# Sorting rows of P in SBUF ahead of their transposes, and loading P and V apart

### What does this kernel compute?

```python
qkv = LN(x) @ qkv_w.T + qkv_b                      # 16 heads of 64
for i, o in enumerate(OFFSETS):                    # 0..32, 48, 64, 96, ..., 1536: 44 offsets
    qk = sum(q * shift(k, o))                      # per position and head
    lg = qk * inv * (1.0 + q @ scale_embed[i]) + pos_bias[i]     # NEG where pos < o
p = softmax(logits)                                # over the 44 offsets
out = sum(p[i] * shift(v, o)) * if_gain
gate = sigmoid(LN(x) @ gate_w.T + gate_b)
x = x + LN(out * gate @ out_w.T + out_b)
# W_real, W_imag (512 x 512) are unfolded from G1, G2
out_real = xr @ W_real.T - xi @ W_imag.T + bias_real   # xr, xi: halves of LN(x)
out_imag = xr @ W_imag.T + xi @ W_real.T + bias_imag
x = x + LN(concat(out_real, out_imag))
```

### What does the change do?

Ahead of the transposes of a unit, two copies inside SBUF (`p_sort`, 8 heads each) now turn its rows from heads innermost into keys innermost, in a new region PH; the transposes read contiguous 112-element rows from there. In the class stage one copy runs on VectorE and one on ScalarE, in the last stage both run on GpSimd. The raw rows have two buffers in place of three and are free after the copies. P (`raw_load`) and V (`v_load`) are loaded by separate calls, three units ahead, all on the SP queue; scatters of P from the class stage on go by the GpSimd queue. The gate weight is loaded in four parts, at steps 4, 6, 8 and 10 of the coarse stage, where it was one burst of four loads. The parts of the query weight are issued one place earlier, and the zero fills of the two images start two places later.

```diff
--- before.py
+++ after.py
@@ -362,7 +362,7 @@
     def evict(eng, dst, src, *waits):
         if eng == "scalar":
             return op("scalar", lambda e: e.copy(dst, src), *waits)
-        return op("vector", lambda e: e.tensor_copy(dst, src), *waits)
+        return op(eng, lambda e: e.tensor_copy(dst, src), *waits)
 
     def s_chunk(b, slot, c8, eng, mm):
         dst = sv(rs, slot * ROW + c8 * 8, [16, WK], [2, 4], [1, 2])
@@ -426,9 +426,9 @@
             k = n // 4
             if k < 8:
                 w_step(k)
-            if 2 <= k < 6:
-                wqt[k - 2] = w_part(rw1, "wq", k - 2, mm)
-            if k:
+            if 1 <= k < 5:
+                wqt[k - 1] = w_part(rw1, "wq", k - 1, mm)
+            if k >= 3:
                 zero_fill(mm)
         if chunk is k_chunk:
             lastk = mm
@@ -547,53 +547,62 @@
         rb = sv(smx, 32, [0, NS], [1, 16])
         pdone[v] = op("vector", lambda e: e.tensor_tensor(po, ti, rb, ALU.mult), rz, scat.get(v - 2))
 
-    def scatter(v):
+    def scatter(v, eng):
         P_ = PP[v % 2]
-        sem = f"sc{v % 2}"
+        sem = f"sc{eng[0]}{v % 2}"
         for k in range(2):
             c = 2 * v + k
-            dma("sync", sem, bass.AP(t["plimg"], c * SKEW + 256, [[32 * SKEW, 64], [1, 528]]),
+            dma(eng, sem, bass.AP(t["plimg"], c * SKEW + 256, [[32 * SKEW, 64], [1, 528]]),
                 P_[k * 64:(k + 1) * 64, 0:528], pdone[v], zl[0])
-            dma("sync", sem, bass.AP(t["plimg"], c * SKEW, [[32 * SKEW, 64], [1, 16]]),
+            dma(eng, sem, bass.AP(t["plimg"], c * SKEW, [[32 * SKEW, 64], [1, 16]]),
                 P_[k * 64:(k + 1) * 64, 528:544])
         for s0, n, p0, st in CGROUPS:
-            scat[v] = dma("sync", sem,
+            scat[v] = dma(eng, sem,
                           bass.AP(t["pcimg"], v * 128 * SKEW + p0 * 16, [[SKEW, 128], [st * 16, n], [1, 16]]),
                           P_[:, s0 * 16:(s0 + n) * 16].rearrange("p (s h) -> p s h", h=16))
 
 
 
     CF = 0
-    PR = [16384 + i * ROW for i in range(3)]
+    PR = [16384 + i * ROW for i in range(2)]
+    PH = 16384 + 2 * ROW
     VB = [16384 + 3 * ROW + i * 2048 for i in range(3)]
     PT = [rv, rs]
-    prfree, vbfree, ptfree = [None] * 3, [None] * 3, [None] * 2
-    blk, ptt = {}, {}
-
-    def unit_load(U, eng, *waits):
-        s, kind, idx = U % 3, "cl"[U // NU], U % NU
+    prfree, vbfree, ptfree, phfree = [()] * 2, [None] * 3, [None] * 2, [None] * 2
+    raw, vld, pcp, ptt = {}, {}, {}, {}
+
+    def raw_load(U, *waits):
+        s, kind, idx = U % 2, "cl"[U // NU], U % NU
         img = t["plimg"] if kind == "l" else t["pcimg"]
         for half in range(2):
-            lp = dma(eng, f"bp{kind}{s}", sv(rk, PR[s], [1, ROW], p0=half * 64, np_=64),
-                     bass.AP(img, (idx * 128 + half * 64) * SKEW, [[ROW, 64], [1, ROW]]), prfree[s], *waits)
+            raw[U] = dma("sync", f"bp{s}", sv(rk, PR[s], [1, ROW], p0=half * 64, np_=64),
+                         bass.AP(img, (idx * 128 + half * 64) * SKEW, [[ROW, 64], [1, ROW]]), *prfree[s], *waits)
+
+    def v_load(U):
+        s, kind, idx = U % 3, "cl"[U // NU], U % NU
         for half in range(2):
             if kind == "l":
                 src = bass.AP(t["vimg"], (HALO + idx * 128 + half * 64 - 48) * D, [[D, WK], [1, D]])
             else:
                 src = bass.AP(t["vimg"], (2 * idx + half) * D, [[32 * D, WK], [1, D]])
-            lv = dma(eng, f"bv{kind}{s}", sv(rk, VB[s] + half * 1024, [1, 1024], np_=WK), src, vbfree[s],
-                     *(vdone[tt] for tt in range(NG * 4)))
-        blk[U] = (lp, lv)
+            vld[U] = dma("sync", f"bv{s}", sv(rk, VB[s] + half * 1024, [1, 1024], np_=WK), src, vbfree[s],
+                         *(vdone[tt] for tt in range(NG * 4)))
+
+    def p_sort(U, hh, eng):
+
+        dst = sv(rk, PH + hh * 8 * WK, [WK, 8], [1, WK])
+        src = sv(rk, PR[U % 2] + hh * 8, [1, 8], [16, WK])
+        pcp[U, hh] = evict(eng, dst, src, raw[U], phfree[hh])
+        if hh == 1:
+            prfree[U % 2] = (pcp[U, 0], pcp[U, 1])
 
     def p_turn(U, hh, b, eng):
 
-        s = U % 3
         for h in range(8):
             tp = op("tensor", lambda e, h=h: e.transpose(
                 bass.AP(ph, b * 1024 + h * 128, [[8192, WK], [1, 128]]),
-                sv(rk, PR[s] + hh * 8 + h, [16, WK]), idb[:]), blk[U][0], bank[b], done=(h == 7))
-        if hh == 1:
-            prfree[s] = tp
+                sv(rk, PH + (hh * 8 + h) * WK, [1, WK]), idb[:]), pcp[U, hh], bank[b], done=(h == 7))
+        phfree[hh] = tp
         bank[b] = ptt[U, hh] = evict(eng, PT[U % 2][0:WK, hh * 1024:(hh + 1) * 1024],
                                      bass.AP(ph, b * 1024, [[8192, WK], [1, 1024]]), tp, ptfree[U % 2])
 
@@ -609,7 +618,7 @@
                         sv(rk, VB[s] + half * 1024 + h * 64, [1, 64], np_=WK),
                         PT[U % 2][0:WK, h * 128 + half * 64:h * 128 + half * 64 + 64],
                         start=True, stop=True, tile_position=(0, r * 64)),
-                        ptt[U, 0], ptt[U, 1], blk[U][1], bank[b], bank[b + 1], done=(hp == 7 and r == 1))
+                        ptt[U, 0], ptt[U, 1], vld[U], bank[b], bank[b + 1], done=(hp == 7 and r == 1))
         vbfree[s] = ptfree[U % 2] = mm
         return mm
 
@@ -617,6 +626,10 @@
         b = qk_pair()
         p_turn(U, 0, b, "scalar")
         p_turn(U, 1, b + 1, "vector")
+
+    def class_sort(U):
+        p_sort(U, 0, "vector")
+        p_sort(U, 1, "scalar")
 
     cpart = {}
 
@@ -682,7 +695,7 @@
     wbig, wo_ = rw0, rq
     vwork = [(tt, half) for tt in range(NG * 4) for half in range(2)]
 
-    bank_v = [None]
+    bank_v, y01free = [None], []
 
     def v_next(n):
         for _ in range(n):
@@ -690,7 +703,7 @@
                 tt, half = vwork.pop(0)
                 mm = v_chunk(tt, half, "scalar")
                 if (tt, half) == (7, 1):
-                    wgt.update(w_load(rw2, "wg", 4, mm))
+                    y01free.append(mm)
                 if (tt, half) == (11, 1):
                     gfree[3] = mm
                 bank_v[0] = mm
@@ -711,29 +724,37 @@
             lastqk = coarse_qs(s)
             if s >= 2:
                 v_next(1)
+            if s in (4, 6, 8, 10):
+                wgt[s // 2 - 2] = w_part(rw2, "wg", s // 2 - 2, *y01free)
         else:
             v_next(len(vwork))
             w = s - 16
             if w == 0:
-                for i in range(3):
-                    prfree[i] = vbfree[i] = lastqk
+                prfree[0] = prfree[1] = (lastqk,)
+                vbfree[0] = vbfree[1] = vbfree[2] = lastqk
+                phfree[0] = phfree[1] = lastqk
                 thfree[0] = thfree[1] = qsfree[5]
                 ptfree[0], ptfree[1] = vst[0], rsfree[0]
                 op("scalar", None, vst[0], vst[1], rsfree[0], rsfree[1], done=False)
                 op("vector", None, vst[0], vst[1], rsfree[0], rsfree[1], done=False)
+                for u in range(2):
+                    raw_load(u, scat[u])
                 for u in range(3):
-                    unit_load(u, "gpsimd", scat[u])
-            elif w + 2 < NU:
-                unit_load(w + 2, "gpsimd", scat[w + 2])
-            else:
-                unit_load(w + 2, "sync", *(scat[v] for v in range(NU)))
+                    v_load(u)
+                class_sort(0)
+                raw_load(2, scat[2])
             g_next(1)
             if w == 0:
                 class_turn(0)
+                class_sort(1)
+            U = w + 3
+            raw_load(U, *((scat[U],) if U < NU else (scat[v] for v in range(NU))))
             if w % 2 == 0:
                 g_next(1)
             class_turn(w + 1)
+            class_sort(w + 2)
             class_pv(w)
+            v_load(U)
             if w == 2:
                 wbl = dma("gpsimd", "wbl", wbig[:], bass.AP(t["wbimg"], 0, [[8192, 128], [1, 8192]]),
                           bank_v[0], wst["free"][0], wst["free"][1])
@@ -743,7 +764,7 @@
             gather(s - 1)
         if s - 3 in range(NU):
             softmax_b(s - 3)
-            scatter(s - 3)
+            scatter(s - 3, "sync" if s < 16 else "gpsimd")
         if s == 24:
             bias_rows()
     smlast = pdone[NU - 1]
@@ -760,10 +781,6 @@
 
     def sc(i, n=1):
         return stt_[:, i:i + n]
-
-    def d_load(tt):
-        if tt < NQ:
-            unit_load(NU + tt, "sync")
 
     def x_again(tt):
         if tt < NQ:
@@ -872,13 +889,18 @@
     for s in range(NQ + 4):
         old, tr, pj = (s - 3 if 0 <= s - 3 < NQ else None, s - 2 if 0 <= s - 2 < NQ else None,
                        s - 1 if 0 <= s - 1 < NQ else None)
-        d_load(s + 2)
+        if s + 3 < NQ:
+            raw_load(NU + s + 3)
         if s + 1 < NQ:
             p_turn(NU + s + 1, 0, 4, "scalar")
+        if s + 2 < NQ:
+            p_sort(NU + s + 2, 0, "gpsimd")
         if old is not None:
             d_fin1(old)
         if s < NQ:
             d_pv(s)
```

(4 more changed lines are left out.)

### Where does the old version spend its time?

The page is one execution under the profiler, slowest core; times in us unless marked ns, Lnnn a source line. Parts: engine busy times, 40 slices in busy tenths (PEclk is TensorE's granted clock), DMA queues, the critical chain, the costliest instruction groups (busy, mean ns, idle before and its releaser), DMA issues.

```text
span 777.9 us, 14941 instructions; the slowest of 8 cores (765.2 to 777.9 us)
## 1 busy us (share of the span) xinstructions
PE 677.9 (87%) x5408; PEld 388.5 (50%) x5408; DVE 407.9 (52%) x764; ACT 328.1 (42%) x463; POOL 240.0 (31%) x315
## 2 busy tenths in 40 slices
PE   1899959999999929999979978799889999999963
PEld 1444524444445515555556655576546656565521
DVE  4555526322242339898627214522546767676772
ACT  3566624433325515655513221132445454545442
POOL 3388888200002313233154342331112121212120
PEclk9999979999999969999988796797999999999996
DMA  7957993963665687767686777259203545454211
GB/s 188 248 177 233 251 251 116 346 225 85 114 179 170 144 185 181 215 175 193 170 199 187 196 118 182 77 138 251 72 1 102 176 129 182 133 172 146 88 55 54
DMA packets 66497, 126.49 MB, mean 163 GB/s; under 512 B 30932, under 2 KB 34132, under 8 KB 65912
## 3 DMA queue, kind: packets, MB, share of 16 engines
q0 software_dynamic: 15456, 54.34, 28.3%
q1 hardware_dynamic: 44488, 56.40, 25.4%
q10 hardware_dynamic: 6480, 14.80, 5.1%
HBM read 85.39 MB, written 50.59 MB: 175 GB/s over the span
## 4 chain that ended last, share of the span: by engine, by line
PE 57%; DMA 12%; DVE 10%; POOL 9%; issue 6%; ACT 5%; DVEq 0%; ACTq 0%; POOLq 0%; SPq 0%
PE ps L307 15%; PE ps L336 12%; PE ps L592 10%; PE ps L799 9%; PE ps L470 4%; POOL rq L227 3%; DMA rk<-pcimg 3%; POOL rq L229 3%; DMA rw<-cimg 2%; PE ps L607 2%; DMA rq<-g 2%; PE ps L488 2%; DMA simg<-rs 2%; DVE stt L253 2%; PE ps L796 1%
## 5 line engine op out<-in xcount | busy, mean ns | idle before, releaser
L307 PE MATMUL ps<-ry,rw 128*128 128x512 f16 x832 | 207.5, 406 | 11.8 <-DMA rw<-wq 8.7
L307 PEld LDWEIGHTS ps<-ry,rw 128*128 128x128 f16 x832 | 82.2, 103 | 113.6 <-issue 35.8
L592 PE MATMUL ps<-idb,rk 128*112 128x128 f16 x512 | 110.9, 369 | 23.6 <-DMA rk<-pcimg 13.1
L592 PEld LDWEIGHTS ps<-idb,rk 128*112 128x112 f16 x512 | 110.7, 303 | 30.5 <-issue 27.1
L336 PE MATMUL ps<-rw,ry 128*128 128x512 f16 x320 | 76.5, 384 | 0.0
L864 POOL TENSOR_TENSOR rq<-rq,rx 128x1024 f32<-128x1024 f32 x14 | 32.9, 2346 | 137.2 <-ACT rx L856 137.2
L365 DVE CAST rs<-ps 128x896 f16<-128x896 f32 x32 | 34.7, 1091 | 75.7 <-PE ps L384 70.1
L799 PE MATMUL ps<-rw 128*128 128x512 f16 x256 | 62.7, 389 | 0.0
L799 PE MATMUL ps<-rq,rw 128*128 128x512 f16 x256 | 61.9, 386 | 0.0
L643 POOL TENSOR_SCALAR ry<-rx,cst 128x512 f16<-128x512 f32 x32 | 25.2, 788 | 97.2 <-ACT rx L640 94.8
L341 ACT CAST rv<-ps 128x512 f16<-128x512 f32 x56 | 32.8, 586 | 49.3 <-PE ps L336 47.7
(11 more groups left out here) (109 smaller groups left out, 997.9 us busy)
## 6 DMA issues: line engine op xcount, KB each, us to landing
rx<-xs SPq DMA_DIRECT2D x21, 512.0 KB, 7.3
rq<-xs SPq DMA_DIRECT2D x16, 512.0 KB, 3.9
out<-rq SPq DMA_DIRECT2D x16, 512.0 KB, 2.7
plimg<-zt POOLq DMA_DIRECT2D x7, 1024.0 KB, 8.8
simg<-rs SPq DMA_DIRECT2D x32, 224.0 KB, 2.9
pcimg<-zt POOLq DMA_DIRECT2D x7, 1024.0 KB, 10.1
vimg<-rv ACTq DMA_DIRECT2D x28, 256.0 KB, 2.7
cimg<-rs ACTq DMA_DIRECT2D x16, 448.0 KB, 3.5
```

Source lines behind the costliest of these rows:

```text
L307: mm = op("tensor", lambda e, ic=ic, wof=wof: e.matmul(ps[:, b * 512:(b + 1) * 512], w[:, wof:wof + 128], yt[:, yo + ic * 512:yo + (ic + 1 ...
L592: tp = op("tensor", lambda e, h=h: e.transpose(bass.AP(ph, b * 1024 + h * 128, [[8192, WK], [1, 128]]), sv(rk, PR[s] + hh * 8 + h, [16, WK ...
```

### How long did it take before?

| what | value |
|---|---|
| three runs | 778.78, 836.18, 842.11 us |
| profiled execution: its time | 779.5 us |
| span of its slowest core (cores 765.2 to 777.9) | 777.9 us |
| PE / DVE / ACT / POOL busy | 87% / 52% / 42% / 31% |
| chain that ended last | PE 57%, DMA 12%, DVE 10%, POOL 9%, issue 6%, ACT 5% |
| PE of it, transposes of P (L592) | 10% |

### Faster or slower?

Faster: a run takes 6.0% less time than it did.

| | before | after |
|---|---|---|
| runs, us | 778.78, 779.62, 836.18, 842.11 | 730.71, 731.56, 735.45, 757.52 |
| median, us | 807.9 | 733.5 |
| ratio, runs at the usual clock | | 0.9401, 95% interval 0.9345 to 0.9457 |

What follows compares the result with a forecast made beforehand. The prediction took TensorE to bound the two stages that use P (busy 133.12 of 140 us in the last), and summed 778 - 26 - 20 - 14 - 9 + 2 = 711 us, in 8 of 10 cases between 680 and 746.

Steps and rivals of the forecast that it cites:

- The mechanism of the copies: Transposes of P: copies move the stride off TensorE, each of 64 groups of eight gives back about 1.06 us, 68 in all.
- the serial chain over VectorE and ScalarE: Last stage: a step of 12.8 us also holds norm, eviction and transposed copy in series; VectorE busy 102.86 of 140 us.
- 20 of 34 freed us: Last stage: of 34 us of TensorE time given back by the copies, 20 us were counted in the total.
- 2 us for first copies and the fuller pipeline: Whole kernel: a cost of about 2 us, added to the forecast time.
- 26 us for them: Class stage: of 34 us of TensorE time freed by the copies, 26 us were counted, VectorE and ScalarE having room.
- 14 us for queues: Class stage and query weight: P loads three ahead on a queue without big weights, and earlier query weight, give about 14 us.
- The early parts: Coarse stage: a 15.2 us gap where gathers queue behind the gate weight's burst; loading it in parts gives back about 9 us.
- The earlier query weight: Query weight: TensorE waited 8.7 us for it; issuing it earlier counted within the about 14 us for queues.
- The slower side: Last stage: slow strided GpSimd copies hold VectorE back, step grows from 12.8 to about 16 us, near 803 us; slower 0.03.

### Why was the prediction right in direction and wrong in size?

**What was measured.** The change made the kernel 6.0% faster (ratio 0.9401, 0.9345 to 0.9457), 779 to about 732 us. The prediction had 711 us with a range of 680 to 746; its sum gave 67 us and 47 came. The main cause of the gain is twofold, as runs with one part undone show. The copies made the transposes cheap: without those of the class stage's 16 units that stage took 12.2 us more, and without those of the last stage's 16 units the last stage took 5.9 us more and the class stage 4.8. The gate weight in four parts took a gap out of the coarse stage: with the burst put back the stage took 15.3 us more, and the kernel about 14 by its ratio to the kernel before. The stretch ahead of the coarse stage lost 6.8 us, which no run took apart.

**The mechanism of the copies was right.** It said that eight transposes at a 32-byte stride take 1.51 us and would take 0.45 us. Sixteen take 0.89 us now at full clock, and their busy time fell by 66 us (68 forecast; 68 on core 4). The Trainium skill bears on it: "SBUF — State Buffer", in the section on the DMA port swizzle, says that reads that stay in a 16-byte line run at full bandwidth and that each crossing to a new line costs. The trace agrees in direction: the weight load of a transpose went from a median of 305 to 130 ns when its rows became contiguous.

**The last stage is the step that failed.** The prediction said that TensorE bounds it because it is busy 133 of 140 us, named the serial chain over VectorE and ScalarE, and still counted 20 of 34 freed us. The stage gained 2.8 us as a whole, and with the copies alone taken out it was 5.9 us longer. In the changed kernel a step of 12.3 us has no TensorE work on its chain; with one of the two statistics instructions left out of each reading on VectorE (1.95 us a step, of which 1.2 lie on the chain) the stage fell by 17.7 us, and in the kernel before by 13.4. In that shortened kernel before, the chain was TensorE alone, at 12.1 us a step. A busy share of 95% was read as one bound, when a second loop of 12.3 us lay right beneath it. The trace of the kernel before shows it: its chain in the last stage, on core 4, changes between the engines within a step (L799 are projection matmuls, L592 transposes of P, L783 the merge on VectorE).

```profile
627.00 1.73 PE ps L799 x8
628.94 1.73 PE ps L799 x8
630.67 1.51 PE ps L592 x8
634.13 1.05 DVE rw L783
```

One stretch of that chain, from 613.3 to 626.6 us, holds no TensorE work at all. The term should have been the distance from 12.8 to that loop: 0.5 us a step. Between the evictions of the transposed block on ScalarE the twelve full steps of core 4 took 153.9 us before and 148.0 after, 5.9 less. The filling and the emptying of the pipeline took most of it back: the first of these intervals grew from 22.3 to 25.5 us, and was 22.3 again with the copies of the last stage left out, and the last two grew from 20.6 to 21.8 us together. The prediction had put 2 us for first copies and the fuller pipeline.

**In the class stage the copies were counted at twice their worth.** It said 26 us for them, and put a part of its 14 us for queues on the waits for P. The stage gained 20.6: 12.2 us by the copies of its own 16 units, 4.8 by those of units 16 and 17 (the first two of the last stage, transposed ahead of it), and, if these add up, 3.6 by the new loads. The freed 33.5 us of TensorE work met two things. First, all transposes now wait for a copy that VectorE and ScalarE do in program order. While VectorE prepares the bias rows (eight instructions and two small loads in the middle of the stage), TensorE stands nearly still (busy 1.9 of 13.6 us, before 12.35 of 16.6); without the rows the class stage is 13.2 us shorter. After such a standstill TensorE is also slower: sixteen transposes took 1.93 us at 456.63 us, where the granted clock of 450 to 460 us is 0.50, the lower of its two levels. Second, the load of P issued just after that of the 2 MB output weight still lands late. In the chain of the changed kernel on core 4, and then of the kernel before:

```profile
420.97 15.17 DMA rk<-pcimg
```

```profile
451.64 17.72 DMA rk<-pcimg
```

The prediction had this wait go away because P no longer shares a queue with the big weights. It stayed at 15 us, with P on another queue than the weight: the transfers of all queues kept the DMA engines busy throughout (share 1.07 at 420 to 425 us in the changed kernel). That the weight's traffic is the cause was read from the traces only; no run moved that load.

**The early parts were put too low.** The gate weight in parts was given 9 us and brought 15.2 in its stage; the whole gap of about 15 us at TensorE went, where the sum took a part. With the burst put back alone the coarse stage was 153.2 us again, as before. This term missed upward by 6 us where the copies missed downward, so the total came nearer to the forecast than its terms; that is luck. The earlier query weight was counted within "about 14 us" of queue gains; the stretch up to the coarse stage lost 6.8 us, beside 8.7 us of waits that are gone. No run separated it from the later zero fills.

**The slower side did not come.** It feared GpSimd copies several times the estimate of 1.4 us each that hold VectorE back. They take 1.8 us, VectorE's merge takes 1.88 us beside them and 1.92 without them, and a last stage without them was longer, not shorter.

### What carries over to other kernels?

Before you take work off an engine that is 95% busy, add up the next loop (here one turn over VectorE and ScalarE with its hand-overs), and look whether the chain of the profile already goes through it: the gain of a step ends there, however much is taken off. A step of preparation that is put ahead of the busy engine inherits the whole program order of the engine that does it, so look at what else stands in that order. And a burst of big loads ahead of a small gather on one queue can cost a stall (here 15 us) that parts with other work between them avoid.

### What did the runs show of the hardware?

The same copy of 128 x 896 f16 at a 32-byte stride within SBUF took 0.96 us on VectorE and 1.82 us on ScalarE and on GpSimd. ScalarE needed 1.01 us for 1024 elements from PSUM, so it took about double per element from the strided rows in SBUF (2.0 against 1.0 ns). An activation of 704 float32 elements within SBUF without that stride took 0.79 us, 1.1 ns each, which points to the stride and not to SBUF; no run separates the two for the copy.

The gate operation on GpSimd takes 0.77 us by itself and up to 2.05 us beside the copies that VectorE now makes. The timeline of the changed kernel on core 4:

```profile
416.17 0.77 POOL L656 TENSOR_SCALAR ry<-rx,cst 128x512 f16<-128x512 f32 x1 [5.15 <-ACT rx L653]
...
417.89 0.69 DVE L365 COPY rs<-ps 112x1024 f16<-112x1024 f16 x1 [4.44 <-PE ps L602]
417.90 2.05 POOL L656 TENSOR_SCALAR ry<-rx,cst 128x512 f16<-128x512 f32 x1 [0.95 <-ACT rx L653]
418.50 0.96 DVE L365 COPY rk<-rk 128x896 f16<-128x896 f16 x1
```

Its mean in the class stage was 1.19 us here; with the class stage's copies left out it was 0.78 us between 400 and 500 us. The Trainium skill, "SBUF — State Buffer", section "SBUF: two separate sides", says that VectorE and GpSimd share one pair of ports, taken as an exclusive lock for a whole instruction by whichever starts first, and by VectorE only in a two-port mode or with two inputs in SBUF. The trace agrees that the two hinder each other: the operation of 2.05 us is 1.28 us longer than the undisturbed one, more than the copy's 0.96. It does not bear out the order: the GpSimd operation began 0.6 us before the copy and was the one that grew, while the copy took its usual 0.96 us. Whether the copy ran in such a mode no run shows. The other direction, VectorE held by the GpSimd copies of the last stage, does not show in VectorE's durations (the merge 1.88 us with them, 1.92 without).
